# Transposing the gated heads of all four tiles on TensorE, one step later

**Profile.** How to read it: one execution, slowest core, us unless ns; L and a number is a source line. 1 busy time by engine, 2 the same in 40 slices (tenths; PEclk the granted TensorE clock), 3 DMA queues, 4 the chain that set the end, 5 groups by cost and what they waited for, 6 DMA issues and landing times.

```text
span 837.7 us, 13607 instructions; the slowest of 8 cores (833.6 to 837.7 us)
## 1 busy us (share of the span) xinstructions
PE 794.8 (95%) x4156; PEld 379.8 (45%) x4156; DVE 518.2 (62%) x1044; ACT 326.4 (39%) x750; POOL 86.8 (10%) x150
## 2 busy tenths in 40 slices
PE   3889769999999999989999999999999999999998
PEld 2334444455445544544444444444444444444443
DVE  5686758878748875867774056762257832477422
ACT  2554665467637643685132204422023320133000
POOL 4127001010000022112133000000000000000000
PEclk9999999999999999999999999999999999999999
DMA  8999966586366699997989742042230142200121
GB/s 244 243 318 186 253 210 202 109 234 192 118 166 158 185 239 210 216 214 140 211 159 186 123 145 82 26 76 76 75 101 2 59 93 78 73 1 1 43 78 57
DMA packets 79768, 116.94 MB, mean 140 GB/s; under 512 B 39377, under 2 KB 39633, under 8 KB 79698
## 3 DMA queue, kind: packets, MB, share of 16 engines
q1 hardware_dynamic: 60544, 71.32, 30.3%
q0 software_dynamic: 18576, 44.57, 25.8%
q10 hardware_dynamic: 578, 0.18, 0.1%
HBM read 113.95 MB, written 16.78 MB: 156 GB/s over the span
## 4 chain that ended last, share of the span: by engine, by line
PE 84%; DMA 5%; DVE 5%; issue 3%; ACT 1%; POOL 0%; SPq 0%; DVEq 0%; ACTq 0%; POOLq 0%
PE pb L857 26%; PE pb L910 25%; PE pb L739 12%; PE pb L728 8%; PE pb L833 6%; DMA wg<-L_attn_W_G 3%; PE pb L702 2%; DMA wvf<-L_attn_Wv 1%; DMA x<-L_attn_X 1%; DVE gated L1391 1%; DVE wo L1311 1%; DVE chain L1371 1%; PE pb L813 1%; PE pb L797 1%; PE pb L817 1%
## 5 line engine op out<-in xcount | busy, mean ns | idle before, releaser
L910 PE MATMUL pb<-hT,w1q 128*128 128x512 bf16 x1024 | 225.0, 380 | 0.8 <-DVE t L1524 0.7
L857 PE MATMUL pb<-w2q,act 128*128 128x512 bf16 x1024 | 221.7, 379 | 0.0
L1164 ACT ACTIVATE u<-pb,be_c 128x512 bf16<-128x512 f32 x128 | 87.8, 687 | 223.5 <-PE pb L910 222.3
L910 PEld LDWEIGHTS pb<-hT,w1q 128*128 128x128 bf16 x1024 | 100.4, 98 | 122.1 <-issue 3.5
L857 PEld LDWEIGHTS pb<-w2q,act 128*128 128x128 bf16 x1024 | 100.2, 98 | 120.8
L1524 DVE SCALAR_TENSOR_TENSOR t<-u,ap_c,pb 128x512 f32<-128x512 bf16 x128 | 95.6, 747 | 46.3 <-ACT u L1164 44.9
L1551 DVE TENSOR_TENSOR t<-pb,gb 128x512 f32<-128x512 f32 x32 | 22.1, 692 | 149.1 <-PE pb L857 149.1
L1528 DVE TENSOR_SCALAR act<-t,vecs_sb 128x512 bf16<-128x512 f32 x128 | 62.3, 486 | 13.7
L739 PE MATMUL pb<-hT,wq 128*128 128x512 bf16 x256 | 61.0, 382 | 2.6 <-ACT hT L957 2.4
L739 PE MATMUL pb<-hT,wk 128*128 128x512 bf16 x256 | 61.0, 381 | 0.0
L833 PE MATMUL pb<-wo,gT 128*128 128x512 bf16 x256 | 60.5, 379 | 0.0
(11 more groups left out here) (144 smaller groups left out, 818.1 us busy)
## 6 DMA issues: line engine op xcount, KB each, us to landing
row<-wmod_T POOLq DMA_DIRECT2D x32, 512.0 KB, 6.0
slot<-wmod_T SPq DMA_DIRECT2D x16, 512.0 KB, 11.3
xres<-L_attn_X SPq DMA_DIRECT2D x32, 256.0 KB, 5.0
x_scratch<-xres SPq DMA_DIRECT2D x32, 256.0 KB, 3.8
slot<-x_scratch SPq DMA_DIRECT2D x16, 512.0 KB, 5.3
w1q<-L_ffn_W POOLq DMA_DIRECT2D x32, 256.0 KB, 16.7
w2q<-L_ffn_W POOLq DMA_DIRECT2D x32, 256.0 KB, 10.1
xres<-x_scratch SPq DMA_DIRECT2D x32, 256.0 KB, 3.1
```

The source lines that it names most:

```text
L857: mm = tensor.matmul(p[:, :], act[:, fk, c * 128:(c + 1) * 128], w2[fk // 8][:, fk % 8, half * 512:(half + 1) * 512], start=(first and fk ...
L910: mm = tensor.matmul(p[:, :], w1[q][:, dk, f * 128:(f + 1) * 128], hT0[:, dk, :], start=(dk == 0), stop=(dk == 7))
L1164: scalar.activation(u_b[n % 2][:, :], bank(key)[:, :], AF.Sin, bias=be_c[:, fk:fk + 1], scale=0.1).then_inc(s_sin, 1)
```

**Timings so far.**

| what | value |
|---|---|
| time, median of 3 runs | 839.66 us (838.72 to 840.66) |
| profiled execution, its own time | 839.42 us |
| its span, slowest core | 837.7 us |
| TensorE matmul busy | 794.8 us (95%) |
| VectorE busy | 518.2 us (62%) |
| ScalarE busy | 326.4 us (39%) |
| chain that ended last, TensorE's share | 84% |
| matmuls of `gt` | 64, 6.9 us busy |
| gated heads transposed by DMA | 16, median 2.7 us from issue to landing |

**Task.**

```python
# per batch row: x is 2048 x 1024, 8 heads of 128
h = layernorm(x) * (1 + ca) + sa
q, k, v = h @ Wq, h @ Wk, h @ Wv               # split into 8 heads
scores = q @ k.T / sqrt(128)                    # times decay gamma_h ** (n - m) for n >= m
Y = normalise_per_head(scores_decayed @ v)
x = x + ga * ((silu(h @ W_G) * Y) @ W_O)        # the gated heads, then the output projection
h = layernorm(x) * (1 + cb) + sb
x = x + gb * (relu(quantum(h @ W1 + b1)) @ W2 + b2)
```

**Change tried.** All 32 heads are transposed by TensorE; the DMA transposes of `gated` are gone. `gt` and ScalarE's `gt_copy` of a head run four steps behind its projections in place of three, so the tail has four of them, ahead of groups 0, 2, 4 and 6, in place of three ahead of groups 0, 3 and 6. What `gt` waits for in bank 5, the states of a head already read, is moved to suit.

```diff
-GT_BY_PE = [n for n in range(32) if n // 8 in (0, 3)]
+GT_BY_PE = [n for n in range(32) if n // 8 in (0, 1, 2, 3)]
 GT_BY_DMA = [n for n in range(32) if n not in GT_BY_PE]
...
-                    last = min(n + 1, 8 * (n // 8) + 7)
+                    last = min(n + 2, 8 * (n // 8) + (6 if n % 8 == 4 else 7))
                     if n < 24:
                         tensor.wait_ge(s_m4, last + 1)
                     else:
...
                     if j == 0:
                         skt(n0 + 7)
                         if n0 in GT_BY_PE:
-                            gt(n0 + 5)
+                            gt(n0 + 4)
                     elif j == 1:
                         av(n0 + 6)
                         kv(n0 + 7)
                     elif j == 3:
                         av(n0 + 7)
-                        if n0 in GT_BY_PE:
-                            gt(n0 + 6)
-                    elif j == 6 and n0 in GT_BY_PE:
-                        gt(n0 + 7)
+                    if j in (2, 4, 6) and n0 in GT_BY_PE:
+                        gt(n0 + 4 + j // 2)
...
-                        if s >= 3 and n in GT_BY_PE:
-                            gt(n - 3)
+                        if s >= 4 and n in GT_BY_PE:
+                            gt(n - 4)
...
                         if n0 in GT_BY_PE:
-                            gt_copy(n0 + 5)
+                            gt_copy(n0 + 4)
...
-                    if j in (3, 6) and 8 * t in GT_BY_PE:
-                        gt_copy(8 * t + 5 + j // 3)
+                    if j in (2, 4, 6) and 8 * t in GT_BY_PE:
+                        gt_copy(8 * t + 4 + j // 2)
...
-                        if s >= 3 and n in GT_BY_PE:
-                            gt_copy(n - 3)
+                        if s >= 4 and n in GT_BY_PE:
+                            gt_copy(n - 4)
```

**Predicted.** TensorE was taken to set the time where the change acts. Waits gained -4.6, added transposes +3.7 and tile-end waits +2.2 gave +1.3 us, less 0.3 us: about +1 us, 840.6 us, range 837.4 to 843.4.

**Outcome.** The kernel needs nearly the same time, 0.35% more.

| | time, median | lowest | ratio to before, 95% interval |
|---|---|---|---|
| before | 840.73 us | 838.70 us | |
| changed | 844.45 us | 841.84 us | 1.0035 (1.002 to 1.005) |

What follows compares the result with a forecast made beforehand.

Steps and rivals of the forecast that it cites:

- Added work: On TensorE: sixteen transposes of four matmuls, about 0.23 us each, 3.7 us in all with nothing to hide behind.
- Waits at the ends of tiles 1 and 2: Ahead of group 2, bank 5 shared: about 2.1 us in place of 0.99 us for mb, 2.2 us lost over both tiles.
- The two times that the forecast names: Second tile's end: group 2 starts near 211.85 us, the last state ends at 214.13 us; a wait of about 2.1 us.
- The waits to be gained back, 4.6 us: Five TensorE waits for the gated head, 7.0 us, four in the first tile, one in the last; some 4.6 us to gain.
- the mask: First tile, VectorE nearly as long as TensorE: skt's wait for the mask was to take back about 2 us.
- The end of tile 3: Last tile: one of the five gated-head waits lies there, counted as cleared; no new wait was forecast there.
- shorter chains behind the idle spells: After TensorE's idle spells: shorter chains were to take another 0.3 us off the sum.
- The other side of the forecast: First tile: VectorE keeps pace, all 7.0 us return, a low-clock spell goes; about 837.2 us. Chance of faster: 0.26.

**Why the prediction was wrong.**

The forecast was 840.6 us, 1 us slower, in a range of 837.4 to 843.4; the change made the kernel 0.35% slower, 2.9 us, and the median of 844.45 us lies above the range. The range was missed narrowly, since the kernel before, timed beside it, was itself 1.1 us above the 839.66 us that the forecast started from; but the slowdown is about three times the forecast one. The direction was right, and so were the added work and the waits at the ends of tiles 1 and 2. What was to be gained back was put too high.

**Main cause.** The change gives TensorE, which sets the time, 3.5 us of transposes that the DMA had done at no cost to it, and takes only 0.9 us from its idle time: 3.2 us less in the first tile, 2.3 us more behind it. Each half was run alone and its profile accounted for in the same way (the timed intervals of the halves each just reach no change). With the longer lag alone TensorE needed 3.5 us less from its first projection to its second feed-forward product, with the engine alone 3.5 us more, and with both 2.2 us more. The 2.2 us arise between the first projection of tile 1 and that of tile 3: there the lag alone changed nothing, the engine alone cost 4.6 us, and both cost 6.8 us, since only together do the waits for the states at the ends of tiles 1 and 2 arise (1.4 us more idle time than with the engine alone) and stretches at the lower clock behind them (1.0 us). The profile holds 2.2 us of the slowdown; the rest of the 2.9 us is within the interval of the timing.

**Added work: right.** Sixteen transposes at 0.23 us were put at 3.7 us; TensorE's work grew by 3.5 us. The Trainium skill, page "VectorE: DVE Perf Modes", section "Rules for kernel authors", advises TensorE for a 128x128 transpose wherever a PSUM destination is fine. In this kernel the runs do not bear it out: the four of a head took TensorE 0.22 us, against 2.7 us from issue to landing by DMA, but the DMA's were hidden and TensorE's were not.

**Waits at the ends of tiles 1 and 2: right.** Ahead of group 2 the transpose must wait until VectorE has read the states of the last head out of the same PSUM bank. About 2.1 us were forecast for each; they were 2.06 and 2.12 us, in place of about 1 us for `mb`, ScalarE's cast of those states. The two times that the forecast names are 2.28 us apart; it comes out at 2.06 us because the transpose added ahead of group 0 starts group 2 some 0.2 us later, which the forecast does not say. With the transpose ahead of group 2 sent to another bank, at the end of every tile, and nothing else changed, it did not wait and the kernel went from 1.0018 to 0.9952 of the time before: the sharing of the bank was the cause, not the earlier place.

**The waits to be gained back, 4.6 us: the step that failed.** The forecast took the 7.0 us of waits for the gated head, let VectorE take back about 2 us through the mask, and entered 4.6 us in its sum, though its own two figures leave 5.0. TensorE's idle time fell by 3.2 us in tile 0 and not at all in the last tile. In tile 0 four waits of 6.05 us in all gave way to 2.99 us of others: 0.5 us for the mask, 2.2 us in three waits for the states in the transpose's bank to be read out, and 0.3 us for ScalarE's copy out of that bank. What was mis-sized is how much faster VectorE could go. Its step of 6.26 us held only 0.57 us of idle time, so without the wait for the gated head TensorE, whose own step was 4.9 us, had to wait for VectorE at the next place where the two meet. VectorE's step fell to 5.74 us, almost without idle time. That the place was the shared bank, and not the mask, was not foreseen either; whether another bank would have brought more in these steps was not run, and VectorE's full rows speak against it.

**The end of tile 3: left out.** The forecast counted the 0.9 us for the gated head there as gained and moved the waits of the other tiles only. But there too a wait came ahead of group 2, 2.9 us for the states, and on half of the cores 0.8 us for `mb` and on all 0.5 to 0.9 us for a copy ahead of group 6, where 3.5 us for `mb` had been. Idle time from the first projection of tile 3 on was 5.3 us before and 5.5 us after. For the further 0.3 us that the forecast took off for shorter chains behind the idle spells it named no row, and no run shows them.

**The low clock: in sum no part of the loss.** In the changed kernel five of the eight cores had a stretch at the lower level of 1.2 GHz behind one of the new 2.1 us waits, and were 1.7 us longer there for it. The kernel before had such a stretch near 375 us on all cores; it is gone on four of the eight, and on six when the changed kernel was run again. In sum the low clock cost 4.0 to 4.3 us in the changed kernel and 4.8 us before.

The other side of the forecast, that all of the waits come back and a low-clock stretch goes too, did not come: VectorE did not keep pace, with a step of 5.7 us.

**What to carry to other kernels.**

Work moved onto the engine that sets the time cost its full duration here; it pays only for what that engine was waiting for because of it, and tiles whose transposes were hidden had no such wait to give. When a wait is cleared by asking later, look down the list of what the same instruction waits for next, the owner of its PSUM bank first of all, and do so in every place where it stands. Then ask how far the engine that it waits for can speed up: its step less its own idle time, here 5.7 us of 6.26, bounds the gain. Of a change in two parts, time each alone: here the lag was worth having (0.9966 of the time before, 0.9931 to 1.0000) and the engine by itself was not. With another bank for the transpose ahead of group 2 the whole change is a gain (0.9952, 0.9934 to 0.9971); whether that is better than the lag alone these two intervals do not tell.

**What was not expected of the hardware.**

The stretch at the lower clock moved with the idle spells and hardly added up. In the kernel before, all eight cores had one near 375 us. In the changed kernel, with waits of 2.05 to 2.14 us ending near 211 and 294 us in place of waits of about 1 us, eleven of the sixteen cores of two executions had one behind such a wait, and only one of these eleven had the one near 375 us too; the other five had it near 375 us alone.
